# A recurrence on TensorE: compact step matrices on VectorE, and smaller filler matmuls

### What is the reference?

```python
def step(S, inp):                     # S: batch, head, n = 32, v = 64
    k_t, v_t, q_t, d_t = inp
    kn = k_t / (norm(k_t) + 1e-6)
    qn = q_t / (norm(q_t) + 1e-6)
    retrieved = einsum('bhnv,bhn->bhv', S, kn)
    delta = v_t - retrieved
    S = tanh(d_t * S + kn[..., None] * delta[..., None, :])
    Sq = einsum('bhnv,bhn->bhv', S, qn)
    return (S, Sq * (Sq * sigmoid(Sq)))
S_final, outs = scan(step, S0, (k, v, q, decay))   # 512 steps
```

### What was edited?

GpSimd does nothing in the recurrence any more. VectorE forms d I - k k in a compact form (128x2048 for a chunk, three operations, `lean_steps`) and then writes it twice into the wide form, scaled by a column of ones and zeros (`widen`, two operations). Key rows are loaded three chunks ahead, and key and value parts two chunks ahead, one DMA for each step as TensorE's advances go on. Results are stored once for each chunk instead of twice. A filler has 128 columns instead of 512, and a half-step with look-ups has none. ScalarE applies one Tanh to a column of zeros before the first step.

```diff
--- recurrence masks, place_masks
-            "same_n": sb("same_n", [P, TWO, RN]), ...
+            "same_n": sb("same_n", [P, RN]), ...
-                nc.vector.tensor_reduce(out=same_n[:, :], in_=same4[:, :, :].rearrange("p (i e) n -> p e n i", e=TWO), op=ALU.add, axis=AXX)
+                nc.vector.tensor_reduce(out=same_n[:, :], in_=same4[:, :, :].rearrange("p j n -> p n j"), op=ALU.add, axis=AXX)
--- recurrence
-    AROWS = PARTS * RH
+    AROWS, PER = PARTS * RH, TC // GROUP
...
-    BUSY = 512
+    BUSY = 128
...
+    FIRST = 3
...
-        k_two, rank = sb("rc_k_two", [P, TC, PAIRS, TWO]), sb("rc_rank", [P, TC, PAIRS, TWO, RN])
+        lean = sb("rc_lean", [P, TC, PAIRS, RN])
...
-        sq_out = sb("rc_sq_out", [P, 2, GROUP // TWO, HH, RV])
+        table = sb("rc_table", [P, 1])
+        sq_out = sb("rc_sq_out", [P, 2, TC // TWO, HH, RV])
...
-        def load_parts(eng, c):
+        def load_parts(eng, c, paced=False):
 
             s, t0 = c % 2, c * TC
             for b in range(B):
                 for a in range(PARTS):
+                    if paced:
+                        eng.wait_ge(arg_ps[0], (c - 2) * TC + FIRST + b * (PARTS + 1) + a)
                     eng.dma_start(k_lean[b][...
+                if paced:
+                    eng.wait_ge(arg_ps[0], (c - 2) * TC + FIRST + b * (PARTS + 1) + PARTS)
                 eng.dma_start(v_lean[b][...
...
-            def store(g):
-                sp.wait_ge(sq_copied, g + 1)
+            def store(c):
+                sp.wait_ge(sq_copied, (c + 1) * PER)
                 for b in range(B):
                     for odd in range(TWO):
                         at = RN * (TWO * b + odd)
-                        sp.dma_start(sq_d[b, odd, :, g * GROUP // TWO:(g + 1) * GROUP // TWO, :, :],
-                                     sq_out[at:at + RH, g % 2, :, :, :]).then_inc(sq_stored[g % 2], 16)
-
-            def load(c):
-
-                sp.wait_ge(m_ready, prepared(c - 2))
-                load_rows(sp, c)
-
-                for b in range(B):
-                    sp.wait_ge(arg_ps[b], last_step(c - 2))
-                sp.wait_ge(blk_ready, prepared(c - 2))
-                load_parts(sp, c)
+                        sp.dma_start(sq_d[b, odd, :, c * TC // TWO:(c + 1) * TC // TWO, :, :],
+                                     sq_out[at:at + RH, c % 2, :, :, :]).then_inc(sq_stored[c % 2], 16)
...
+            sp.wait_ge(lean_ready, prepared(0))
+            load_rows(sp, 2)
             for c in range(CHUNKS):
-                for g in range(TC // GROUP):
-                    if c > 0:
-                        store((c - 1) * (TC // GROUP) + g)
+                if c > 0:
+                    store(c - 1)
                 if c + 2 < CHUNKS:
-                    load(c + 2)
+                    sp.wait_ge(blk_ready, prepared(c))
+                    load_parts(sp, c + 2, paced=True)
+                if c + 3 < CHUNKS:
+                    sp.wait_ge(lean_ready, prepared(c + 1))
+                    for j in range(J):
+
+                        sp.wait_ge(arg_ps[0], c * TC + FIRST + B * (PARTS + 1) + j)
+                        load_rows(sp, c + 3, (j,))
...
-        @block.gpsimd
-        def _(pool):
-            for c in range(CHUNKS):
-                ...
-            def chunk_rank_one(c, steps):
-                ...
-            def subtract(c, i):
-                ...
+            def lean_steps(c, i):
+
+                s, steps, done = c % 2, pieces(c)[i], prepared(c) - len(pieces(c)) + i + 1
+                n, at, now = len(steps), slice(steps.start, steps.stop), slice(c * TC + steps.start, c * TC + steps.stop)
+                if done > 1:
+                    dve.wait_ge(m_ready, done - 1)
+                nc.vector.tensor_tensor(lean[:, at, :, :], bc(same_n[:, :].unsqueeze(1).unsqueeze(1), P, n, PAIRS, RN),
+                                        bc(dcol[:, :, :, now].rearrange("p b h t -> p t (b h)").unsqueeze(3), P, n, PAIRS, RN), ALU.mult)
+                if i == 0:
+                    dve.wait_ge(row_in[s], (c // 2 + 1) * ROW_LD)
+                nc.vector.tensor_tensor(k_row[:, s, at, :, :], k_row[:, s, at, :, :],
+                                        bc(kcol[:, :, :, now].rearrange("p b h t -> p t (b h)").unsqueeze(3), P, n, PAIRS, RN),
+                                        ALU.mult).then_inc(rank_ready, 1)
+                dve.wait_ge(rank_ready, done)
+                nc.vector.tensor_tensor(lean[:, at, :, :], lean[:, at, :, :], k_row[:, s, at, :, :],
+                                        ALU.subtract).then_inc(lean_ready, 1)
+
+            def widen(c, i):
+
+                s, steps, done = c % 2, pieces(c)[i], prepared(c) - len(pieces(c)) + i + 1
+                at = slice(steps.start, steps.stop)
+                if c >= 2:
+
+                    for b in range(B):
+                        dve.wait_ge(arg_ps[b], last_step(c - 2))
+                dve.wait_ge(lean_ready, done)
+                for e in range(TWO):
+                    last = nc.vector.tensor_scalar(step_m[:, s, at, :, e, :], lean[:, at, :, :], own_two[:, e:e + 1], None, ALU.mult)
+                last.then_inc(m_ready, 1)
...
             for i, steps in enumerate(pieces(0)):
-                chunk_rank_one(0, steps)
-                subtract(0, i)
+                lean_steps(0, i)
+                widen(0, i)
                 blocks(0, steps)
                 if i == 0:
                     queries(0)
+            lean_steps(1, 0)
             for c in range(CHUNKS):
                 if c > 0:
                     collect(2 * c - 1)
                 if c + 1 < CHUNKS:
+                    widen(c + 1, 0)
                     blocks(c + 1, pieces(c + 1)[0])
                     queries(c + 1)
-                    subtract(c + 1, 0)
                 collect(2 * c)
                 if c + 2 < CHUNKS:
-                    chunk_rank_one(c + 2, pieces(c + 2)[0])
+                    lean_steps(c + 2, 0)
             collect(GROUPS - 1)
...
             load_parts(act, 1)
+            act.activation(table[:, :], zeros[:, 0:1], ACT.Tanh)
...
                     if b == B - 1 and t % TWO == 0 and t > 0:
                         look_up(t - TWO)
-                    keep_busy(nc, ps[:, SPARE, :], zeros, 1, BUSY)
+                    else:
+                        keep_busy(nc, ps[:, SPARE, :], zeros, 1, BUSY)
```

More of the change, by code:

```diff
@@ L1120, in recurrence_masks @@
     return {"same4": sb("same4", [P, J, RN]), "row_heads": sb("row_heads", [KR, KR // J, J]), "row_halves": sb("row_halves", [KR, KR // RH, HH]),
-            "same_n": sb("same_n", [P, TWO, RN]), "own": sb("own", [P, J]), "own_two": sb("own_two", [P, TWO]),
+            "same_n": sb("same_n", [P, RN]), "own": sb("own", [P, J]), "own_two": sb("own_two", [P, TWO]),
             "own_rows": sb("own_rows", [KR, J]), "own_half": sb("own_half", [KR, HH])}
@@ L1609, in recurrence @@
         state = sb("rc_state", [P, B, RING, HH, RV])
-        sq_out = sb("rc_sq_out", [P, 2, GROUP // TWO, HH, RV])
+        table = sb("rc_table", [P, 1])
+        sq_out = sb("rc_sq_out", [P, 2, TC // TWO, HH, RV])
         same_n, own, own_two, own_rows, own_half = (masks[n] for n in ("same_n", "own", "own_two", "own_rows", "own_half"))
         ps = ctx.enter_context(nc.psum_tensor("rc_ps", [P, 8, 512], F32))
-        dve_step, two_ready, sq_in = sem("rc_dve_step"), sem("rc_two_ready"), sem("rc_sq_in")
+        dve_step, sq_in = sem("rc_dve_step"), sem("rc_sq_in")
         row_in = [sem("rc_row_in0"), sem("rc_row_in1")]
         parts_in = [sem("rc_parts_in0"), sem("rc_parts_in1")]
-        faded_ready, rank_ready, m_ready, blk_ready, q_ready = sem("rc_faded_ready"), sem("rc_rank_ready"), sem("rc_m_ready"), sem("rc_blk_ready"), sem("rc_q_ready")
+        rank_ready, lean_ready, m_ready, blk_ready, q_ready = sem("rc_rank_ready"), sem("rc_lean_ready"), sem("rc_m_ready"), sem("rc_blk_ready"), sem("rc_q_ready")
         arg_ps = [sem(f"rc_arg_ps{b}") for b in range(B)]
@@ L1621, in recurrence @@
         block = ctx.enter_context(nc.Block())
-        ROW_LD, PARTS_LD = J * 16, B * (PARTS + 1) * 16
+        ROW_LD, PARTS_LD, STORES = J * 16, B * (PARTS + 1) * 16, B * TWO
         def last_step(c):
@@ L1634, in prepared, with load_rows @@
             return len(pieces(0)) + c
-        def load_rows(eng, c):
-            for j in range(J):
+        def load_rows(eng, c, heads=range(J)):
+            for j in heads:
                 eng.dma_start(k_row[RN * j:RN * (j + 1), c % 2, :, :, :].rearrange("p t x n -> p (t x n)"),
                               bc(kr_d[j, c * TC:(c + 1) * TC].rearrange("t x n -> (t x n)").unsqueeze(0), RN, TC * PAIRS * RN)).then_inc(row_in[c % 2], 16)
-        def load_parts(eng, c):
+        def load_parts(eng, c, paced=False):
             s, t0 = c % 2, c * TC
@@ L1674, in store @@
                         at = RN * (TWO * b + odd)
```

(32 more changed lines are left out.)

### What does the profiler show before the change?

One profiled execution on the slowest core, in us unless ns is written; L12 is line 12 of the kernel. 1 busy time (PEld: TensorE's weight loads), 2 busy tenths in 40 slices (PEclk: granted clock), 3 DMA queues, 4 the chain that ended last, 5 costly groups with the idle time before them and its releaser, 6 DMA issues. The chain is left out here.

```text
span 1550.4 us, 35344 instructions; the slowest of 8 cores (1539.1 to 1550.4 us)
## 1 busy us (share of the span) xinstructions
PE 1300.3 (84%) x13486; PEld 700.2 (45%) x13486; DVE 868.8 (56%) x1153; ACT 542.3 (35%) x1519; POOL 526.3 (34%) x229
## 2 busy tenths in 40 slices
PE   4576666748638999999999999999999999967784
PEld 1222235423214555555555555555555555535552
DVE  3799946846639345364463644546546355232574
ACT  2654412336512333333333333333333333354133
POOL 4558955514332321312213122131221312102550
PEclk9687888868869999999999999999999999987776
DMA  3000020000783131231222213223122231000000
GB/s 65 1 1 1 0 55 1 0 0 1 84 105 66 47 83 44 58 72 46 69 72 56 74 46 81 60 55 75 46 78 49 68 76 45 19 18 0 1 1 14
DMA packets 95654, 67.20 MB, mean 43 GB/s; under 512 B 74753, under 2 KB 84098, under 8 KB 91266
## 3 DMA queue, kind: packets, MB, share of 16 engines
q1 hardware_dynamic: 94866, 64.07, 18.9%
q10 hardware_dynamic: 624, 0.88, 0.2%
HBM read 54.44 MB, written 10.49 MB: 42 GB/s over the span
## 5 line engine op out<-in xcount | busy, mean ns | idle before, releaser
L1808 ACT ACTIVATE rc_state<-rc_ps 128x128 f32<-128x128 f32 x1024 | 283.6, 277 | 603.2 <-PE rc_ps L1828 603.2
L1828 PE MATMUL rc_ps<-rc_state,rc_step_m 64*64 64x64 f32 x8192 | 459.2, 230 | 0.7 <-ACT rc_state L1808 0.7
L1723 POOL TENSOR_TENSOR rc_step_m<-rcm_same_n,dcol 128x4096 f32<-128x4096 f32 (+1 forms) x33 | 229.8, 6966 | 642.8 <-PE rc_ps L1828 620.2
L128 PE MATMUL rc_ps<-zeros 128*128 128x512 bf16 x1118 | 417.8, 388 | 28.0 <-PEq L92 28.0
L1828 PEld LDWEIGHTS rc_ps<-rc_state,rc_step_m 64*64 64x64 f32 x8192 | 318.4, 133 | 263.2 <-issue 263.2
L1819 PE MATMUL rc_ps<-rc_v_blk,rc_k_blk 72*128 72x128 bf16 x1024 | 235.0, 230 | 4.8 <-DVE rc_v_blk L1767 4.8
L1765 DVE TENSOR_SCALAR rc_k_blk<-rc_k_lean,rcm_own_rows 72x512 bf16<-72x512 bf16 (+1 forms) x264 | 73.8, 340 | 234.9 <-DMA rc_v_lean<-vp_d 234.9
L128 PEld LDWEIGHTS rc_ps<-zeros 128*128 128x128 bf16 x1118 | 110.2, 99 | 98.6 <-issue 90.4
L1663 DVE TENSOR_TENSOR rc_rank<-rc_k_row,rc_k_two 128x4096 f32<-128x4096 f32 (+1 forms) x32 | 143.1, 4470 | 18.0 <-DMA rc_k_row<-kr_d 13.4
L1781 DVE COPY rc_sq_out<-rc_ps 128x512 f32<-128x512 f32 x64 | 43.9, 686 | 194.0 <-PE rc_ps L1845 194.0
L1755 DVE TENSOR_TENSOR rc_step_m<-rc_step_m,rc_rank 128x4096 f32<-128x4096 f32 (+1 forms) x33 | 141.4, 4285 | 0.3 <-DVE rc_rank L1663 0.3
(11 more groups left out here) (255 smaller groups left out, 1063.5 us busy)
## 6 DMA issues: line engine op xcount, KB each, us to landing
rc_k_row<-kr_d SPq DMA_DIRECT2D x128, 256.0 KB, 4.8
rc_v_lean<-vp_d SPq DMA_DIRECT2D x60, 144.0 KB
rc_k_lean<-kp_d SPq DMA_DIRECT2D x180, 24.0 KB
sq_d<-rc_sq_out SPq DMA_DIRECT2D x256, 16.0 KB
vp_d<-pr_v_parts SPq DMA_DIRECT2D x8, 384.0 KB, 6.6
by_token<-sq_d SPq DMA_DIRECT2D x32, 64.0 KB, 2.8
kp_d<-pr_k_parts SPq DMA_DIRECT2D x8, 192.0 KB, 7.3
prw_cv<-in_L_attn_b_v_conv_w SPq DMA_DIRECT2D x1, 1024.0 KB, 5.5
```

The source lines that it names most:

```text
L128: nc.tensor.matmul(ps[:, 0:columns], zeros[:, 0:P], zeros[:, 0:columns], start=True, stop=True, skip_group_check=True)
L1723: pool.tensor_tensor(step_m[:, s, at, :, :, :].rearrange("p t x e n -> p t x (e n)"), bc(same_n[:, :, :].rearrange("p e n -> p (e n)").uns ...
L1808: act.activation(state[:, b, (t + 1) % RING, :, :], ps[:, 2 * b + t % 2, 0:HH * RV].rearrange("p (h v) -> p h v", v=RV), ACT.Tanh).then_in ...
L1828: last = nc.tensor.matmul(ps[at, 2 * b + t % 2, h * RV:(h + 1) * RV], step_m[at, c % 2, t % TC, b * HH + h, :, :].rearrange("p e n -> p (e ...
```

### How fast was the old version?

| what | value |
|---|---|
| device time, median of 3 (lowest, highest) | 1556.6 us (1545.75, 1567.52) |
| profiled execution: its time, span of the slowest core | 1552.19 us, 1550.4 us |
| PE busy, share of the span | 1300.3 us, 84% |
| DVE busy | 868.8 us, 56% |
| ACT busy | 542.3 us, 35% |
| POOL busy | 526.3 us, 34% |
| mean granted clock, by core | 0.907 to 0.919 |
| DMA | 67.20 MB, mean 43 GB/s |

### What did the forecast say?

TensorE's own queue was taken to bound the recurrence, about 890 us of the run. Saving 0.80 us per pair of steps, times 256, gives 205 us, less a few microseconds for gaps: 1358 us, between 1335 and 1415.

### Did it help?

Faster: a run takes 14.0% less time than it did.

The changed kernel takes 1338.9 us (median of 4, 1338.55 to 1340.11) against 1562.06 us before (median of 4, 1545.75 to 1574.53). The ratio is 0.8603, with a 95% interval of 0.8528 to 0.8678; it leaves out the slow execution of before at 1574.53 us, without which that median is 1556.6 us. In the profiled executions the span of the slowest core goes from 1550.4 to 1337.2 us, 213.2 us less.

A forecast was written before the change was run, and what follows sets the result against it.

The forecast's parts named there:

- What sets the pace: In the recurrence, TensorE's own queue sets the pace; smaller or omitted fillers save 0.80 us per two steps, 205 us altogether.
- Preparation: In each chunk of 16 steps, VectorE alone needs 15 to 17 us of 21.4 us, so it keeps up.
- The step that failed: GpSimd dropping out, earlier loads and fewer stores lie off the path before and only keep TensorE unblocked; no saving counted.
- a falling clock: In the recurrence, smaller fillers leave TensorE too idle, granted clock falls to 1.2 GHz, about 1,795 us; chance 0.08.
- a few microseconds for gaps that don't shrink: In the recurrence, gaps that don't shrink with the filler take a few microseconds off the 205 us saving.

### Why was the prediction right, and where its reasons fell short?

The prediction was 1358 us (1335 to 1415), faster; measured were 1338.9 us.

- **What sets the pace.** The prediction said that TensorE's own queue sets the pace of the recurrence, that a filler of 128 instead of 512 columns takes 0.16 us off a plain half-step (one batch of one step, without look-ups), and that leaving it out takes 0.32 us off one with look-ups: 2.67 instead of 3.47 us for two steps, 205 us in all. The advances of the changed kernel start 0.60 and 0.87 us apart, 2.67 us a pair, and the stretch from first to last advance takes 684.3 instead of 888.0 us, 203.7 us less. With the fillers put back and everything else kept changed the kernel took 1550.94 us, beside 1553.92 us for the kernel before. **The smaller and omitted fillers are the main cause of the gain, 204 of the 213 us between the profiled executions.**

- **Preparation.** It said that VectorE alone would need 15 to 17 us of each chunk (16 steps) of 21.4 us. Its own terms add up to 15.1 to 17.5 us. The changed kernel has VectorE busy for 68.5 of 100 us, 14.6 us a chunk, and TensorE doesn't wait for it. It was no need, though: with the new fillers and one Tanh ahead, the old preparation too kept pace on the one core whose clock held (685.6 us from first to last advance).

- **The step that failed** is the one on the other parts of the change (preparation on VectorE alone, earlier and spread loads, fewer stores): "none of this lies on the path before, and it should only keep TensorE unblocked". They were put at nothing, and a falling clock had a chance of 0.08. The fillers' time was counted, but not what the fillers were there for. With the new fillers alone the kernel took 1748.46 us, 12.6% slower than before: the granted clock fell to 0.50 (from 2.4 to 1.2 GHz) on all cores in the profiled execution and stayed there. The falling clock was named as the way to end slower, with half-steps of 1.0 and 1.4 us and 1795 us; it came out at 0.95, 1.38 and 1748 us. What was wrong is its condition. It isn't the share of fillers by itself that lets the clock fall: without any filler between the steps seven of eight cores kept 1.00 and took at most 1294 us. Each fall to 0.50 between first and last advance, in the profiled executions, came in or just behind a gap of TensorE of 0.38 to 2.22 us, and the other parts of the change keep such gaps few and short:
  - the loads spread over the steps. With them issued at once, and all else as changed, the kernel took 1731.24 us and every core lost its clock, behind gaps of 1.04 to 1.69 us in the profiled execution. Spread out, as in the changed kernel, the longest gap was 0.71 us and no core lost it. That spreading is the part that is shown to be needed; it was luck for the number that it came with the fillers.
  - the Tanh ahead of the first step. Without it, ScalarE's table load (1.28 us) leaves TensorE waiting for 1.00 us after its second advance; in three of four executions one or two cores lost their clock, and the kernel took 1662 to 1736 us instead of 1341. But three of these four cores took 1661 to 1669 us, between those that lost it at 536 to 544 us in other kernels (1705 to 1715) and at 671 to 694 us (1623 to 1634): by this estimate some 600 us in, and not at the wait. With the new fillers alone, where the clock had also just been at 0.50 ahead of the first step, six of eight cores lost it at the wait. So the Tanh is shown to take away the wait, and what that is worth in the changed kernel stays open.
  - the rest. With the old preparation and stores, but new fillers, spread loads and the Tanh ahead, one to three cores still lost the clock in each of four executions (1507 to 1678 us). Whether GpSimd's absence or the fewer stores make the difference stays open.

- **The start was no term of the sum.** The first advance comes 7.8 us earlier. In the kernel before, VectorE's first product of 128x2048 elements took 8.02 us at 460.77 us, while GpSimd's product of 459.47 to 466.64 us ran, and 2.28 us when it was done again at 474.13 us with GpSimd idle. So the first blocks were ready only at 474 us, TensorE had run out of start-up matmuls at 469, its clock fell, and the 24 fillers ahead of the first step took 8.1 us instead of 5.3 in the changed kernel. The timeline of the kernel before on VectorE, TensorE and GpSimd:

```profile
460.77 8.02 DVE L1663 TENSOR_TENSOR rc_rank<-rc_k_row,rc_k_two 128x2048 f32<-128x2048 f32 x1 [4.80 <-DMA rc_k_row<-kr_d]
...
474.02 0.37 PE L1819 MATMUL rc_ps<-rc_v_blk,rc_k_blk 72*128 72x128 bf16 x2 [4.76 <-DVE rc_v_blk L1767]
...
474.13 2.28 DVE L1663 TENSOR_TENSOR rc_rank<-rc_k_row,rc_k_two 128x2048 f32<-128x2048 f32 x1
```

```profile
459.47 7.17 POOL L1723 TENSOR_TENSOR rc_step_m<-rcm_same_n,dcol 128x4096 f32<-128x4096 f32 x1
```

  The product ends 2.15 us after GpSimd's. The Trainium skill, "SBUF — State Buffer", section "Who interferes with whom", says that a VectorE instruction with two SBUF inputs contends with a GpSimd instruction that reads SBUF, that the shared port pair is an exclusive lock, and that the order of issue decides who is blocked. The trace agrees: GpSimd's product started first, and VectorE's ended 2.15 us after it, about the 2.28 us that it takes alone; the copy out of PSUM, with GpSimd at work (762.04 us), took its usual 0.69 us.

- **The size.** The forecast of 1358 us was 19 us high. From a reference of 1556.6 us, 205 us would have given 1352, and "a few microseconds for gaps that don't shrink" were taken off the saving. No such gaps came; the start (7.8 us) and the part behind the recurrence (1.7 us) came on top, and the profiled execution of before took 1552.19 us, 4.4 less than the reference.

### What carries over to other kernels?

A filler has a price and a task. Its price can be read from the starts of the instructions; its task only from what the clock does when it is gone, so ask what interrupts TensorE (a first table load, a burst of loads, a late buffer) before thinning fillers, and take those interruptions away in the same change. A filler can also buy safety: with one more of 128 columns behind the look-ups the kernel took 1390.52 us, and no core had a gap of 0.3 us. With eight cores the slowest decides, so a rare gap on one core costs as much as a common one: look at the clock of every core and at several executions. Here the thinner fillers alone cost 12.6%, all the rest without them changed nothing clear of noise (1550.94 beside 1553.92 us), and together they are worth 14%.

### What did the runs show of the hardware?

- The clock has memory. The same stream of small matmuls held 1.00 from first to last advance where nothing interrupted it, and stayed at 0.50 for 1080 us once it had fallen (2217 matmul records in 200 us, engine busy in all of them). Under fillers of 512 columns, one behind the other from 474.2 us, it came back in the kernel before (0.50 from 473.0 to 479.8 us). Gaps of 0.33 to 0.71 us were outlived in the changed kernel. In the other kernels with fillers of 128 columns, gaps of 0.87 to 2.22 us later than the first steps mostly were not (one of 0.88 and one of 1.20 us were), and 0.61 us once was too much, while the wait of 1.00 us for the table load was outlived by all eight cores of the profiled execution of the changed kernel without the Tanh ahead. The length of a gap alone doesn't decide it.
- Bursts of data DMA at a share near 1.0 for some 4 us were followed by TensorE stopping within an advance, with no wait in the program. The Trainium skill, "Runtime: NRT & Kernel Launch", section "Instruction fetch mechanics", says that each engine refills its instruction buffer in 16 KiB blocks by its own DMA queue, mostly hidden. The page of the changed kernel's profile agrees on the size (109 instruction packets, 1.79 MB). The trace agrees on the rest as far as the loads are spread out: for 784 packets of 16 KB on eight cores between first and last advance, six gaps of 0.33 to 0.71 us. With the loads issued at once the gaps were up to 1.69 us long, and each took its core's clock or was followed by one that did.
- The kernel before has the same bursts, and on none of its eight cores such a gap. There two steps take 3.47 us instead of 2.67, so the instructions of one packet last longer; that this is why is not tested by itself, but with one filler more, at 2.83 us for two steps (724.0 us for 256 pairs), the gaps were gone too.
- A granted clock of 0.81 appeared on some cores in some runs. Up to some 520 us it cost 4 to 5 us (core 0 with the filler added behind the look-ups: 728.0 instead of 724.0 us from first to last advance). With the old preparation and spread loads, cores 6 and 7 had it from 683 to 846 us and from 961 us on, without a gap before it, and took 724 to 725 us from first to last advance instead of the 687 to 688 us of cores 1 and 2. It was not studied.
